# Sinkhorn normalisation: 49 iterations in five blocks in place of seven

**Trace summary.** One profiled execution on the slowest core, in us unless ns is written; L12 is line 12 of the kernel. 1 busy time (PEld: TensorE's weight loads), 2 busy tenths in 40 slices (PEclk: granted clock), 3 DMA queues, 4 the chain that ended last, 5 costly groups with the idle time before them and its releaser, 6 DMA issues. The chain is left out here.

```text
span 4114.3 us, 101435 instructions
## 1 busy us (share of the span) xinstructions
PE 3419.0 (83%) x33000; PEld 2513.5 (61%) x33000; DVE 3415.7 (83%) x5437; ACT 2634.4 (64%) x5350; POOL 2670.7 (65%) x2449
## 2 busy tenths in 40 slices
PE   8258758869989989998998999999999999852778
PEld 6212225457777777777777777777777777740222
DVE  6969126069999999999999999999999999787850
ACT  5644347667767766776776776777677666555434
POOL 0011110059999999998998999999999999301111
PEclk9669879979999999999999999999999999975879
DMA  9136379542112112212312211221221111550735
GB/s 318 65 90 187 92 213 373 182 82 60 50 41 67 54 38 57 60 40 51 71 40 48 65 50 38 57 60 44 58 60 40 40 40 40 190 205 1 216 94 141
DMA packets 362400, 382.80 MB, mean 93 GB/s; under 512 B 80781, under 2 KB 212493, under 8 KB 361613
## 3 DMA queue, kind: packets, MB, share of 16 engines
q1 hardware_dynamic: 240078, 240.94, 20.4%
q10 hardware_dynamic: 121856, 135.82, 11.7%
HBM read 240.91 MB, written 135.79 MB: 92 GB/s over the span
## 5 line engine op out<-in xcount | busy, mean ns | idle before, releaser
L1514 POOL TENSOR_TENSOR scan_ch<-scan_hs,scan_c_bc 128x512 f32<-128x512 f32 x2048 | 2531.8, 1277 | 286.2 <-DMA scan_c_bc<-projected 148.5
L1475 DVE TENSOR_TENSOR_SCAN scan_hs<-scan_decay,scan_h_last,scan_bx 128x512 f32<-128x512 f32 x2048 | 2438.3, 1258 | 30.9 <-ACT scan_decay L1341 20.0
L1341 ACT ACTIVATE scan_decay<-scan_neg_dt,scan_a_pos 128x512 f32<-128x512 f32 x2048 | 1394.0, 711 | 12.6 <-DVE scan_hs L1475 12.6
L1556 PE MATMUL scan_bx<-scan_b_diag,scan_u_time 64*128 64x128 f32 x16384 | 1199.5, 286 | 200.4 <-DVE scan_hs L1475 192.9
L1556 PEld LDWEIGHTS scan_bx<-scan_b_diag,scan_u_time 64*128 64x128 f32 x16384 | 1003.4, 189 | 401.1 <-DVE scan_hs L1475 321.9
L1575 PE MATMUL scan_acc<-scan_ident,scan_ch 128*128 128x128 f32 x8192 | 1191.0, 282 | 5.1 <-POOL scan_ch L1514 2.4
L1575 PEld LDWEIGHTS scan_acc<-scan_ident,scan_ch 128*128 128x128 f32 x8192 | 885.3, 141 | 246.5 <-POOL scan_ch L1514 72.9
L458 POOL TENSOR_TENSOR ffn_mixed_rows<-ffn_mixed_rows,ffn_const 128x16 f32<-128x16 f32 x4 | 11.6, 2895 | 466.1 <-DVE ffn_mixed_rows L307 466.1
L1311 ACT ACTIVATE scan_ln1p<-scan_work 128x512 f32<-128x512 f32 x128 | 76.7, 599 | 309.9 <-PE scan_work L1533 309.9
L592 PE MATMUL ffn_yp<-ffn_wb,ffn_xpT 128*128 128x512 f32 x512 | 254.3, 643 | 0.0
L468 POOL TENSOR_TENSOR ffn_pre_blk<-ffn_const,ffn_ms 128x128 f32<-128x128 f32 x64 | 26.8, 422 | 348.7 <-PE ffn_xp L576 265.9
(11 more groups left out here) (185 smaller groups left out, 3563.9 us busy)
## 6 DMA issues: line engine op xcount, KB each, us to landing
ffn_xh<-x_dram SPq DMA_DIRECT2D x32, 1024.0 KB, 6.3
x<-ffn_mixed_rows ACTq DMA_DIRECT2D x128, 256.0 KB, 4.0
project_xh<-x SPq DMA_DIRECT2D x32, 1024.0 KB, 7.1
normed<-project_xT ACTq DMA_DIRECT2D x8, 4096.0 KB, 16.7
scan_xn<-normed SPq DMA_DIRECT2D x128, 256.0 KB, 4.1
scan_x_blk<-x SPq DMA_DIRECT2D x128, 256.0 KB, 3.6
scan_c_bc<-projected SPq DMA_DIRECT2D x32, 1024.0 KB, 9.8
x<-scan_o_sb ACTq DMA_DIRECT2D x128, 256.0 KB, 4.0
```

The lines of the kernel that those rows point to most:

```text
L1341: A.activation(decay[:, n % RSLOTS, :], neg_dt[:, j % 2, :], ACT.Exp, scale=a_pos[:, j % DT, n:n + 1]).then_inc(s["decay"], 1)
L1475: V.tensor_tensor_scan(hs[:, n % HSLOTS, :], decay[:, n % RSLOTS, :], bx[n // 2 % 2][:, n % 2::2], h_last[:, j % DT, n:n + 1], ALU.mult, A ...
L1514: POOL.tensor_tensor(ch[:, n % GSLOTS, :], hs[:, n % HSLOTS, :], c_bc[:, par, n, :], ALU.mult).then_inc(s["scaled"], 1)
L1556: mm = PE.matmul(bx[p % 2][:, first:first + P], u_time[rows, j % 2, a, :], b_diag[rows, par, p, a, :, :].rearrange("p t e -> p (t e)"), st ...
```

**Starting point.**

| what | value |
|---|---|
| median of the timed runs | 4126.04 us |
| the profiled execution's own time | 4116.15 us |
| its span | 4114.3 us |
| mean granted TensorE clock | 0.927 of full speed |
| VectorE busy | 3415.7 us (83%) |
| ScalarE busy | 2634.4 us (64%) |
| TensorE busy | 3419.0 us (83%) |
| L702 on ScalarE (Ln of the factors) | 28 times, 0.309 us median |
| L704 on ScalarE (Exp of z) | 28 times, 0.416 us median |

**Reference program.**

```python
def sinkhorn_log(logits, num_iters=50, tau=0.1):
    Z = logits / tau
    def step(carry, _):
        u, v = carry
        u = -logsumexp(Z + v[..., None, :], axis=-1)
        v = -logsumexp(Z + u[..., :, None], axis=-2)
        return (u, v), None
    (u, v), _ = scan(step, (u0, v0), None, length=num_iters)
    return exp(Z + u[..., :, None] + v[..., None, :])
...
x_norm = x * rsqrt(mean(x * x) + RMS_EPS)
H_res = (1 - g) * I + g * sinkhorn_log(x_norm @ W_res.T + H_res_base)
H_pre, H_post = softmax(x_norm @ W_pre.T + H_pre_base), softmax(x_norm @ W_post.T + H_post_base)
y = einsum('btnc,btn->btc', x_streams, H_pre) @ W_branch
out = einsum('btij,btjc->btic', H_res, x_streams) + einsum('btc,btn->btnc', y, H_post)
...
x = x + 0.5 * ffn(layernorm(x)); x = x + scan(layernorm(x)); x = x + 0.5 * ffn(layernorm(x))
```

**Change tried.** The blocks have 10, 10, 10, 10 and 9 iterations. VectorE loops over the first four and has the last as code of its own. On ScalarE the five absorptions stand at new places among the row sums and squares, and in the second half three groups are mixed between two absorptions, in straight code in place of a loop with two.

```diff
-ITERS_PER_ABSORB = 7
-ABSORBS = 7
+ABSORBED = (10, 10, 10, 10, 9)
+ABSORBS = len(ABSORBED)
...
             for c in range(FIRST_PAIRS, pairs):
                 logits_of_pair(c, c % 2)
-                if c == FIRST_PAIRS + 1:
+                if c == FIRST_PAIRS + 2:
                     absorb_functions(0, 0)
             logits_in(pairs - 2)
             part_in(pairs - 1)
             logits_in(pairs - 1)
+            sum_rows(EARLY, EARLY + 20)
             absorb_functions(0, 1)
-            sum_rows(EARLY, EARLY + 20)
+            sum_rows(EARLY + 20, RH)
+            row_means()
             absorb_functions(0, 2)
-            sum_rows(EARLY + 20, EARLY + 40)
+            square_rows(EARLY, EARLY + 28)
             absorb_functions(0, 3)
-            sum_rows(EARLY + 40, RH)
-            row_means()
-            square_rows(EARLY, EARLY + 10)
+            square_rows(EARLY + 28, RH)
             absorb_functions(0, 4)
-            square_rows(EARLY + 10, EARLY + 30)
-            absorb_functions(0, 5)
-            square_rows(EARLY + 30, RH)
-            absorb_functions(0, 6)
             begin_mix(0)
             for h in range(2):
                 mixed(h, h)
             softmax_functions(1)
-            with act.Fori(0, ABSORBS - 1, 1) as a:
-                for h in range(2):
-                    mixed(a * 2 + 2 + h, h)
+            for a in range(ABSORBS - 1):
+                for n in range(3 * a + 2, 3 * a + 5):
+                    mixed(n, n % 2)
                 absorb_functions(1, a)
             mixed(GH - 2, 0, 1)
             mixed(GH - 1, 1, 0)
...
-                    for i in range(ITERS_PER_ABSORB):
+                    for i in range(iterations):
...
-                        if i < ITERS_PER_ABSORB - 1:
+                        if i < iterations - 1:
...
-                with dve.Fori(0, ABSORBS, 1) as a:
-                    absorb(a)
-                c.steps += ABSORB_STEPS * ABSORBS
+                with dve.Fori(0, ABSORBS - 1, 1) as a:
+                    absorb(a, ABSORBED[0])
+                absorb(ABSORBS - 1, ABSORBED[-1])
+                c.steps += sum(absorb_steps(n) for n in ABSORBED)
```

More of the change, by code:

```diff
@@ L53, with absorb_steps @@
 TAU_INV = 10.0
-ITERS_PER_ABSORB = 7
-ABSORBS = 7
+ABSORBED = (10, 10, 10, 10, 9)
+ABSORBS = len(ABSORBED)
 ASKS = 6 + 2 * ABSORBS
-ABSORB_STEPS = 12 * ITERS_PER_ABSORB - 3
-STEPS = 30 + ABSORB_STEPS * ABSORBS
+def absorb_steps(iterations):
+    return 12 * iterations - 3
+STEPS = 30 + sum(absorb_steps(n) for n in ABSORBED)
 EARLY = 16
@@ L893, in weights_of, with absorb @@
                 first = c.steps
-                def absorb(a):
+                def absorb(a, iterations):
                     dve.wait_ge(s["given"], half * ASKS + 6 + a * 2)
-                    ca = Chain(dve, s["sink"], half * STEPS + first + a * ABSORB_STEPS)
-                    for i in range(ITERS_PER_ABSORB):
+                    ca = Chain(dve, s["sink"], half * STEPS + first + a * absorb_steps(ABSORBED[0]))
+                    for i in range(iterations):
                         if i:
@@ L918, in absorb @@
                                     ALU.add).then_inc(s["ask"], 1)
-                    assert ca.steps == ABSORB_STEPS, ca.steps
-                with dve.Fori(0, ABSORBS, 1) as a:
-                    absorb(a)
-                c.steps += ABSORB_STEPS * ABSORBS
+                    assert ca.steps == absorb_steps(iterations), ca.steps
+                with dve.Fori(0, ABSORBS - 1, 1) as a:
+                    absorb(a, ABSORBED[0])
+                absorb(ABSORBS - 1, ABSORBED[-1])
+                c.steps += sum(absorb_steps(n) for n in ABSORBED)
                 dve.wait_ge(s["given"], half * ASKS + ASKS)
```

**Estimate beforehand.** The prediction took VectorE's four Sinkhorn chains, which TensorE waits for, to set the start of the mixing. Saving 13.6 us less 2 us of ScalarE lateness, about 12 us, gave 4114 us, range 4105 to 4122.

**Outcome.** Faster: a run takes 0.57% less time than it did.

With five blocks the kernel takes 4103.37 us, the median of six runs (4093.01 to 4105.73), against 4124.7 us before in the same comparison (4117.06 to 4133.06). The ratio is 0.9943, 95% interval 0.9928 to 0.9959: about 23 us, 17 to 30.

What follows compares the result with a forecast made beforehand.

Steps and rivals of the forecast that it cites:

- a charge for lateness: Second halves: ScalarE late by 0.2 to 0.3 us in each of four three-mix blocks, about 2 us over both calls.
- nothing else was to move: Outside the four chains: no gain or loss entered the sum, which was 13.6 less 2, about 12 us.
- the chain term: VectorE's four Sinkhorn chains: two fewer absorptions at 1.70 us net save 3.4 us in each, 13.6 us in all.
- The regrouped sums and squares: First halves, ScalarE: regrouping row sums and squares between absorptions should hold nothing up.
- some 5 us for each of the old absorptions: First halves: ScalarE waits this long for each absorption, with only row sums and squares between.
- The feared way to slower: Three mixes of 9.1 us make eight blocks 2.6 us late each: 21 us lost against 13.6, 4133 us; slower 0.03.
- TensorE's idle time ahead of the coefficients: Before L556, 224.1 us, released by VectorE's L943: the chain sets the mixing's start, so its savings shorten the span.

**Why the prediction was wrong on the time, and right on the mechanism.**

**The main cause.** Two of seven absorptions were taken out of each of four chains on VectorE that TensorE waits for before it mixes, and each had cost 1.70 us. A chain runs from the Exp that ends the logarithmic step to the Exp of the last absorption. That cause is shown twice over. In the trace the four chains fell from 133.08, 134.55, 132.50 and 134.33 us to 129.42, 130.98, 129.22 and 131.02 us, 13.8 us in all, and the fall was 13.3 to 14.1 us in every profile of a kernel with five blocks in both calls. And with ten absorptions more per chain than before (sixteen blocks of 3 and one of 1) the chains grew by 68.9 us and the time by 67.6 us (61 to 73): 1.7 us an absorption, passed to the end. The forecast had this term as 1.70 us and 13.6 us, and that held.

**The step that failed first: a charge for lateness.** The prediction took 2 us off the 13.6 because three mixes between absorptions seemed as long as ten iterations (25.4 against 25.3 us), so that ScalarE would come late. It took the time of two mixes, 16.95 us, times 1.5, which gives the third 8.48 us. In the eight blocks after the change the third mix took 7.4 to 7.6 us. And the first two did not always need 16.95 us: they took 14.4 to 14.5 us in three blocks and 16.1 to 17.3 us in the others, according to how long ScalarE waited for TensorE in them. From Exp to readiness for the next Ln, ScalarE took 22.1 to 25.1 us for three mixes, always less than the 25.3 to 25.9 us that VectorE took from the Exp to the factors, and it stood idle for 0.56 to 3.22 us in front of each Ln that follows three mixes. The charge should have been nothing: the second halves' chains shortened by 3.6 and 3.3 us, the first halves' by 3.7 and 3.3 us.

**The step that failed second, and cost the forecast more: nothing else was to move.** The prediction held all stages outside the chains constant, added nothing for them, and put the low end at 4105 us. The median fell to 4103.4 us, 21 us under that of before and 17 to 30 us by the interval; a second timing of the same kernel gave 20 us, and so did the kernel with ScalarE's mixes put back into a loop. The forecast of 4114 us was 10.6 us too high: 1.8 us are the charge and the size of the chain term, 1.3 us are the base (the median before was 4126.0 us of three runs when the forecast was made, and 4124.7 us of six in the comparison), and 7.5 us lie beyond the chains. By the other comparisons of five blocks 6 us and more lie there.

Where those come from stays open. The change in the first call alone gained 15 us (10 to 21) with 6.6 us in its chains; in the second call alone it gained 7 us (2 to 11), all in its chains. That points to the first call, but it doesn't show that the extra belongs to the change: seven blocks with the new form of code in both calls gained 7 us (3 to 10) though their chains grew by 2.1 us, so some 9 us beyond the chains appeared with no absorption removed and no sum regrouped. A hidden price of absorptions is out, since forty more of them cost in the runs what they cost in the trace. ScalarE's straight code is not seen to give it, since with the loop put back the gain was 20 us as well. The regrouped sums and VectorE's last block as code of its own were not tried each alone. No profile shows the stage that gets faster: in the executions profiled no stage but the chains is consistently shorter, and the stretch between the two calls' chains, with projection and scan in it, took 3214 to 3231 us in kernels that run the same code there.

**What also held.** The regrouped sums and squares held nothing up in the first halves: ScalarE stood idle for at least 0.24 us in front of every Ln there. One reading of theirs was too smooth, though: ScalarE did not wait some 5 us for each of the old absorptions. At the second one of the first call it did not wait at all, and that block took 19.54 us where the shortest took 18.88 us, so some of the first chain's 3.7 us may be lateness that went. The feared way to slower, three mixes of 9.1 us each, did not come near: 22.1 to 25.1 us for three.

**What the profile offered and a reader could misuse.** TensorE's idle time ahead of the coefficients, 224.1 us before, was the argument that the chains set the end. It is right as an argument about who is waited for, and wrong as a gauge: it was 223.1 us after. In the first halves it fell by 5.6 us each; in the second halves it rose by 4.8 and 5.3 us, since the mixing ahead of the wait ended earlier as well.

**What to carry to other kernels.**

Price a periodic step by its seam (the interval across it less the interval without it), multiply by how often it stands on the chain that others wait for, and test the product with a large dose: ten more per chain settled the price, where two fewer left 6 us and more in doubt. When two units of work between two waits become three, don't scale the time of the two by 1.5: it holds waits for other engines, and the third mix here took 7.5 us where the scaling gave 8.5. And where the timed gain exceeds what the traced chain can hold, try the change in one place at a time, and try a program of the same form that does the old work, before calling the rest an effect of the mechanism.

**What was not expected of the hardware.**

VectorE's loop over blocks is not free. With the seven blocks in straight code the chains were 4.8 us shorter, and a block of 7 that nothing else lengthens took 18.79 us in place of 18.88, which is 2.5 us of it over 28 blocks. With three blocks, two of them passes of a loop with 17 iterations, VectorE stood idle after the jump back for 2.87 us in front of its first instruction with no releaser in the trace, and its second block in the first call's first half took 46.39 us against 44.23 us for the first; the instruction queue q14 moved 1.88 MB against 1.59 MB before. The Trainium skill, page "Runtime: NRT & Kernel Launch", section "Instruction fetch mechanics", says that a taken branch to a target outside the pages held on the chip makes the engine fetch the page before it goes on. The trace of the 17-iteration loop agrees as far as it goes, with 2.87 us of idle time; which pages were held at that moment no run shows. After the jumps back in the changed kernel's loop of 10 iterations, VectorE was idle for 0.58 us, until ScalarE's Exp, as it was with 7.

The stages that the change does not touch differ between executions by more than expected: from the end of the first call's last chain to the start of the second call's first one, 3219.6 us before and 3225.2 us after, and from 3214.4 to 3230.9 us over all kernels, with the same code in between.
